# Two causal attentions with transposed scores, the row maximum as spare operand rows, and part of the probabilities in f16 halves

**Profile.** One profiled execution on the slowest core, in us unless ns is written; L12 is line 12 of the kernel. 1 busy time (PEld: TensorE's weight loads), 2 busy tenths in 40 slices (PEclk: granted clock), 3 DMA queues, 4 the chain that ended last, 5 costly groups with the idle time before them and its releaser, 6 DMA issues. The chain is left out here.

```text
span 1817.4 us, 27427 instructions
## 1 busy us (share of the span) xinstructions
PE 1530.0 (84%) x9332; PEld 1198.5 (66%) x9332; DVE 1030.9 (57%) x2283; ACT 770.6 (42%) x1782; POOL 182.1 (10%) x566
## 2 busy tenths in 40 slices
PE   5577779989876857767799999999969999999967
PEld 3454457763545724445578888888857888878756
DVE  5678655557575658898456666666653333323334
ACT  3677533325313336676244333433334333333323
POOL 0000000000253000000000000000003333333110
PEclk9899889979796876797699999999988999999998
DMA  7211021100000012110221111111020000000000
GB/s 237 83 56 51 20 84 48 59 1 1 1 1 1 0 49 80 46 46 35 87 73 63 56 56 55 55 55 55 1 116 1 1 1 1 0 0 1 1 1 24
DMA packets 32453, 72.61 MB, mean 40 GB/s; under 512 B 3555, under 2 KB 14179, under 8 KB 30581
## 3 DMA queue, kind: packets, MB, share of 16 engines
q1 hardware_dynamic: 32372, 71.57, 11.2%
HBM read 64.15 MB, written 7.41 MB: 39 GB/s over the span
## 5 line engine op out<-in xcount | busy, mean ns | idle before, releaser
L723 PE MATMUL bank<-layer_experts_x_parts,yer_experts_weight_parts 128*128 128x512 f32 (+1 forms) x1584 | 388.7, 395 | 2.4 <-ACT layer_experts_work L774 2.4
L723 PEld LDWEIGHTS bank<-layer_experts_x_parts,yer_experts_weight_parts 128*128 128x128 f32 (+1 forms) x1584 | 278.9, 182 | 72.2 <-ACT layer_experts_work L774 3.0
L736 PEld LDWEIGHTS bank<-yer_experts_weight_parts,yer_experts_hidden_parts 128*128 128x128 f32 (+1 forms) x1584 | 205.7, 190 | 21.8 <-DVE yer_experts_hidden_parts L850 6.9
L736 PE MATMUL bank<-yer_experts_weight_parts,yer_experts_hidden_parts 128*128 128x256 f32 (+1 forms) x1584 | 212.3, 283 | 5.6 <-DVE yer_experts_hidden_parts L850 5.6
L357 PE MATMUL bank<-ident,layer_attention_work 128*128 128x128 f32 x640 | 147.0, 336 | 82.4 <-DVE layer_attention_work L476 52.9
L838 DVE TENSOR_TENSOR layer_experts_work<-bank,layer_experts_work 128x512 f32<-128x512 f32 (+1 forms) x132 | 91.1, 690 | 184.2 <-ACT layer_experts_work L782 184.2
L357 PEld LDWEIGHTS bank<-ident,layer_attention_work 128*128 128x128 f32 x640 | 81.5, 162 | 147.6 <-ACT layer_attention_work L420 71.6
L782 ACT ACTIVATE layer_experts_work<-bank 128x512 f32<-128x512 f32 (+1 forms) x132 | 78.7, 596 | 185.5 <-PE bank L723 185.5
L430 ACT ACTIVATE layer_attention_work<-bank 128x128 f16<-128x128 f32 (+3 forms) x256 | 112.0, 437 | 94.4 <-PE bank L367 93.5
L790 ACT ACTIVATE yer_experts_hidden_parts<-layer_experts_work 128x512 fp32r<-128x512 f32 (+1 forms) x132 | 83.5, 633 | 155.1 <-DVE layer_experts_work L843 155.1
L470 DVE TENSOR_REDUCE layer_attention_work<-bank 128x1 f32<-128x128 f32 (+3 forms) x256 | 125.0, 488 | 41.4 <-PE bank L350 36.2
(11 more groups left out here) (289 smaller groups left out, 2246.1 us busy)
## 6 DMA issues: line engine op xcount, KB each, us to landing
layer_experts_ring<-in_l_gu SPq DMA_DIRECT2D x10, 1280.0 KB, 5.8
layer_attention_big<-qk_parts SPq DMA_DIRECT2D x128, 96.0 KB
layer_experts_combine_b<-combine_weights SPq DMA_DIRECT2D x18, 512.0 KB, 3.8
layer_experts_ring<-in_l_down SPq DMA_DIRECT2D x10, 640.0 KB, 7.1
qk_parts<-layer_attention_big SPq DMA_DIRECT2D x8, 768.0 KB, 6.3
layer_attention_big<-qk_parts SPq DMA_DIRECT2D x64, 64.0 KB
layer_experts_ring<-in_l_gu SPq DMA_DIRECT2D x8, 352.0 KB, 4.2
layer_attention_wq<-in_l_wq SPq DMA_DIRECT2D x1, 2048.0 KB, 9.8
```

Of the source, the lines that this page charges most:

```text
L723: last = pe.matmul(c.bank[2 * (k % 2) + m][0:rows, :], split_weights(ch, 0, a)[:, kk, m, :], x_parts[:, b, kk, half * 512:(half + 1) * 512 ...
L736: last = pe.matmul(Y[t // 2][:, (t % 2) * D:(t % 2 + 1) * D], hidden_parts[0:rows, a, k % 2, q * P:(q + 1) * P], split_weights(k // 2, 1, ...
```

**Old kernel.**

- time, median of 3 runs: 1813.69 us (1812.26 to 1820.58)
- span of the profiled execution: 1817.4 us
- TensorE matmul busy: 1530.0 us, 84%
- TensorE weight load busy: 1198.5 us, 66%
- VectorE busy: 1030.9 us, 57%
- ScalarE busy: 770.6 us, 42%
- GpSimd busy: 182.1 us, 10%
- instructions: 27427

**Reference program.**

```python
x = x + _L0_attn_ref(_layernorm(x), Wq, Wk, Wv, Wo, bo)      # first attention
...                                                          # experts, scan, mlp
x = x + _L2_attn_ref(_layernorm(x), w_q, w_k_down, w_v_down, q_to_latent, v_up, w_out)   # third attention
...                                                          # experts, attention, mlp
# first:
scores = jnp.where(causal, jnp.einsum('bhqd,bhkd->bhqk', q, k), -jnp.inf)
attn = jax.nn.softmax(scores * scale, axis=-1)
ctx = jnp.einsum('bhqk,bhkd->bqhd', attn, v)
# third, with q_latent (64 wide) and one latent_k for all heads:
raw = jnp.einsum('bthl,bsl->bhts', q_latent, latent_k) / jnp.sqrt(jnp.float32(l))
logits = jnp.where(causal, raw, -jnp.inf)
logits = jnp.where(band & causal, raw * (1.0 + RA_ALPHA), logits)   # band: |t - s| < 64
ctx = jnp.einsum('bhts,bshd->bthd', jax.nn.softmax(logits, axis=-1), V)
```

**Modification.** The scores are made twice. Once with the queries on partitions, for the maximum alone; 8 query tiles are packed in 5 banks a head. GpSimd cuts the negated maxima into three bf16 parts, TensorE turns them into three rows, and ScalarE (third) or VectorE (first) puts them on partitions 96 to 98 of the queries' operand, where the keys' operand holds ones. The second time keys are on partitions, again 5 banks a head, and the product adds the shift by these rows; the exponential then writes probabilities already turned. In the third, near the diagonal the band product comes between, so there the shift is added by matmuls of its own. In 3 of 5 banks the probabilities are cut into f16 halves (ScalarE and GpSimd), in the other 2 they go into the matmul as float32 with a whole V of 17 columns, the last being ones, which gives the row sum. Operands have 96 rows (6 products, not 8) and 4 slots; loops are written out. The buffers are the part's own (the shared ones are no longer taken, and the latents have their own). Lines taken out stand in the listing above and are left out here, as are buffers, constants and the unchanged projections.

```diff
 def attention(nc, c, name, q_chunks, k_chunks, v_chunks, w_out, scale, before, bias, band, extra_loads):
...
+    SLOTS_HEADS = 4
...
+    own = lambda n, shape, dt=F32: c.part_sb(n, shape, dt)
+    VW = HD + 1
+    PACKS = 5
+    TOTAL = PACKS * NH
+    SHIFT = 96
+    ROWS_SHIFTED = SHIFT + PARTS3
...
+    parts = [[own(f"parts{a}{m}", [P, PARTS3, TOK], BF16) for m in range(DC)] for a in range(2)]
...
+    probs = own("probs", [P, 3, SEQ])
+    hi, lo = own("hi", [P, 3, SEQ], F16), own("lo", [P, 3, SEQ], F16)
+    shift_parts = own("shift_parts", [P, 2, QTOK, P], BF16)
...
+    ctxT = own("ctxT", [P, 2, D])
...
+    NATURAL, TURNED, CROSS, CTX = c.bank[0:2], c.bank[2], c.bank[3:6], c.bank[6:8]
...
+    NATURAL_PACKS = [[(0, 3, 0)], [(0, 2, 0), (0, 0, 384)], [(1, 3, 0)], [(1, 2, 0), (1, 0, 384)],
+                     [(0, 1, 0), (1, 1, 256)]]
+    CROSS_PACKS = [[(0, 0, 0)], [(0, 1, 0), (0, 3, 384)], [(1, 0, 0)], [(1, 1, 0), (1, 3, 384)],
+                   [(0, 2, 0), (1, 2, 256)]]
+    IN_TWO = [True, False, True, False, True]
+    width = lambda m: SEQ - m * P
+    two_done = lambda g: sum(IN_TWO[j % PACKS] for j in range(g + 1))
+    SHIFT_LAG, CROSS_LAG, FINISH_LAG, VALUES_LAG, CONTEXT_LAG = 5, 7, 8, 11, 17
+    LOW_LAG = (FINISH_LAG if band else CROSS_LAG) + 2
+    STEPS = TOTAL + CONTEXT_LAG
...
+            def load_head(h):
+                slot, at = h % SLOTS_HEADS, 0
+                for i in range(PARTS3):
+                    n = PARTS3 - i
+                    for a in range(2):
+                        all_rows = c.parts_dram[a][:, h * HD:(h + 1) * HD, :]
+                        src = all_rows[0:n] if a == 0 else all_rows[i:i + 1].to_broadcast([n, HD, TOK])
                         sp.dma_start(stacked[at:at + n * HD, slot, a, :], src)\
                             .then_inc(head_loaded[slot], 16)
+                    at += n * HD
...
+        @block.gpsimd
...
+            if band:
+                pool.memset(only_shift, 0.0)
+            link(pool.memset(v_parts, 0.0))
...
+            link(pool.memset(v_parts[:, :, :, 0, HD:VW], 1.0))
+            link(pool.memset(stacked[SHIFT:P, :, :, :], 1.0))
+            if band:
...
+            def shift(h):
+                slot = h % 2
+                at = lambda i: shift_parts[:, slot, :, SHIFT + i]
+                pool.wait_ge(s["max_done"], PACKS * (h + 1))
+                if h >= 2:
+                    pool.wait_ge(s["shift_turned"], 2 * h - 2)
+                link(pool.tensor_copy(at(0), negmax[:, slot, :]))
+                link(pool.tensor_tensor(shift_rest[:, 0, :], negmax[:, slot, :], at(0), ALU.subtract))
+                link(pool.tensor_copy(at(1), shift_rest[:, 0, :]))
+                link(pool.tensor_tensor(shift_rest[:, 1, :], shift_rest[:, 0, :], at(1), ALU.subtract))
+                pool.tensor_copy(at(2), shift_rest[:, 1, :]).then_inc(s["shift_ready"], 1)
+            def low(g):
+                pool.wait_ge(s["hi_ready"], two_done(g))
+                if g >= 3:
+                    pool.wait_ge(s["pv_done"], g - 2)
+                pool.tensor_tensor(lo[:, g % 3, :], probs[:, g % 3, :], hi[:, g % 3, :], ALU.subtract)\
+                    .then_inc(s["lo_ready"], 1)
+            for t in range(STEPS):
+                if t >= PACKS - 1 and t % PACKS == PACKS - 1 and t // PACKS < NH:
+                    shift(t // PACKS)
+                g = t - LOW_LAG
+                if 0 <= g < TOTAL and IN_TWO[g % PACKS]:
+                    low(g)
...
+            def natural(t):
+                h, p = divmod(t, PACKS)
+                slot, S = h % SLOTS_HEADS, NATURAL[t % 2]
+                if p == 0:
+                    pe.wait_ge(head_loaded[slot], 96 * (h // SLOTS_HEADS) + 96)
+                if t >= 2:
+                    pe.wait_ge(s["max_done"], t - 1)
+                for n, (b, i, at) in enumerate(NATURAL_PACKS[p]):
+                    q0, wide = b * SEQ + i * P, (i + 1) * P
+                    pe.matmul(S[:, at:at + wide], stacked[0:SHIFT, slot, 0, q0:q0 + P],
+                              stacked[0:SHIFT, slot, 1, b * SEQ:b * SEQ + wide],
+                              start=(n == 0), stop=False, skip_group_check=True)
+                    last = pe.matmul(S[:, at + i * P:at + wide], c.identb, c.causal, start=False,
+                                     stop=True, skip_group_check=True)
+                last.then_inc(s["natural_done"], 1)
+            def turn_shift(h, b):
+                pe.wait_ge(s["shift_ready"], h + 1)
+                if h or b:
+                    pe.wait_ge(s["shift_placed"], 2 * h + b)
+                for i in range(SEQT):
+                    last = pe.matmul(TURNED[:, i * P:(i + 1) * P], shift_parts[:, h % 2, b * SEQT + i, :],
+                                     c.identb, start=True, stop=True)
+                last.then_inc(s["shift_turned"], 1)
+            def cross(g):
+                h, p = divmod(g, PACKS)
+                slot, S = h % SLOTS_HEADS, CROSS[g % 3]
+                pe.wait_ge(s["shift_placed"], 2 * h + (1 if p < 2 else 2))
+                if g >= 3:
+                    pe.wait_ge(s["probs_ready"], g - 2)
+                first = True
+                for b, m, at in CROSS_PACKS[p]:
+                    k0, q0, wide = b * SEQ + m * P, b * SEQ + m * P, width(m)
+                    far = min(NEAR, wide) if band else 0
+                    if far < wide:
+                        pe.matmul(S[:, at + far:at + wide], stacked[0:ROWS_SHIFTED, slot, 1, k0:k0 + P],
+                                  stacked[0:ROWS_SHIFTED, slot, 0, q0 + far:q0 + wide],
+                                  start=first, stop=False, skip_group_check=True)
+                        first = False
+                    if far:
+                        pe.matmul(S[:, at:at + far], stacked[0:SHIFT, slot, 1, k0:k0 + P],
+                                  stacked[0:SHIFT, slot, 0, q0:q0 + far],
+                                  start=first, stop=False, skip_group_check=True)
+                        first = False
+                    last = pe.matmul(S[:, at:at + P], c.identb, causalT, start=False, stop=True,
+                                     skip_group_check=True)
+                last.then_inc(s["cross_done"], 1)
+            def shift_near(g):
+                h, p = divmod(g, PACKS)
+                slot, S = h % SLOTS_HEADS, CROSS[g % 3]
+                pe.wait_ge(s["banded"], g + 1)
+                for b, m, at in CROSS_PACKS[p]:
+                    q0, near = b * SEQ + m * P, min(NEAR, width(m))
+                    last = pe.matmul(S[:, at:at + near], only_shift[0:ROWS_SHIFTED, :],
+                                     stacked[0:ROWS_SHIFTED, slot, 0, q0:q0 + near],
+                                     start=False, stop=True, skip_group_check=True)
+                last.then_inc(s["cross_shifted"], 1)
+            def values(g):
+                h, p = divmod(g, PACKS)
+                pe.wait_ge(s["probs_ready"], g + 1)
+                if IN_TWO[p]:
+                    pe.wait_ge(s["lo_ready"], two_done(g))
+                if p == 0 and h >= 2:
+                    pe.wait_ge(s["ctx_ready"], h - 1)
+                first = p == 0
+                for b, m, at in CROSS_PACKS[p]:
+                    for i in range(m, SEQT):
+                        cols = slice(at + (i - m) * P, at + (i - m + 1) * P)
+                        to = (b * SEQT + i) * PARTS3 * VW
+                        if IN_TWO[p]:
+                            for half in (hi, lo):
+                                last = pe.matmul(CTX[h % 2][:, to:to + PARTS3 * VW], half[:, g % 3, cols],
+                                                 v_parts[:, b * SEQT + m, h, :, :], start=first,
+                                                 stop=False, skip_group_check=True)
+                                first = False
+                        else:
+                            last = pe.matmul(CTX[h % 2][:, to:to + VW], probs[:, g % 3, cols],
+                                             v_whole[:, b * SEQT + m, h, :], start=False,
+                                             stop=False, skip_group_check=True)
                 last.then_inc(s["pv_done"], 1)
+            for t in range(STEPS):
+                if t < TOTAL:
+                    natural(t)
+                h, b = divmod(t - SHIFT_LAG, PACKS)
+                if b < BATCH and 0 <= h < NH:
+                    turn_shift(h, b)
+                if 0 <= t - CROSS_LAG < TOTAL:
+                    cross(t - CROSS_LAG)
+                if band and 0 <= t - FINISH_LAG < TOTAL:
+                    shift_near(t - FINISH_LAG)
+                if 0 <= t - VALUES_LAG < TOTAL:
+                    values(t - VALUES_LAG)
...
+        def place_shift(copy, h, b):
+            copy(stacked[SHIFT:ROWS_SHIFTED, h % SLOTS_HEADS, 0, b * SEQ:(b + 1) * SEQ],
+                 TURNED[SHIFT:ROWS_SHIFTED, :]).then_inc(s["shift_placed"], 1)
...
...
+            def exp(g):
```

(127 more changed lines are left out.)

95 lines of the change are left out of this document (39 added, 56 removed).

**Predicted.** TensorE was taken to bound the first loop and VectorE the third. Savings of 28 us in the first and 6 in the third, sum 34, gave 1780 us, range 1748 to 1808.

**Outcome.** Slower: a run takes 1.9% more time than it did.

The changed kernel took 1848.43 us (median of 4 runs, 1845.44 to 1856.96) against 1812.97 us before: 1.0187 of its time, 95% interval 1.015 to 1.0223. It is slower by 35 us. The profiled execution grew by 28.9 us, from 1817.4 to 1846.3 us.

A forecast was written before the change was run, and what follows sets the result against it.

The forecast's parts named there:

- TensorE near 7.1 us a head, 7.9 us the head, in the first loop: First loop: TensorE stays near 7.1 us a head and becomes the bound; 7.9 us a head saves 38 us, 28 after filling.
- The third loop bound by VectorE, 10.2 us a head: Third loop: VectorE's 10.1 us a head loses about 1; 10.2 a head saves 14 us, less 8 for filling: 6.
- Work moved to GpSimd, which stands idle, costs nothing: Both loops: idle GpSimd takes three subtractions of 1.04 us and five small steps, some 5 us a head.
- Filling and draining 10 and 8 us: Longer filling, draining and extra copies of V cost some 10 us in the first loop; filling costs 8 in the third.
- The wait for operand rows goes: First loop: TensorE's 16.3 us of waiting for the next head's operand rows should go, rows coming three heads ahead.
- Values: eight float32 matmuls a head: Both loops, per head: of 40 f16 value matmuls 24 stay and 8 become float32; no time given for them.
- The way to slower that was named: Both loops: if shift and band hand-overs do not hide, 11.5 us a head, 20 us of filling, about 1845 us; slower 0.08.

**Why the prediction was wrong.**

The prediction was 1780 us, 34 below the kernel before; the measured time was 1848, 35 above it. **Main cause:** TensorE stands idle at a place where it waits for the row maxima that GpSimd cuts into three parts, 1.65 us in eight of the 16 heads of the first attention and 1.23 us in nearly every head of the third, because the program turns them only one bank of scores after the last maximum is found. With that wait the first loop ran at a granted clock of 0.71, where the kernel before had 0.88. With every later stage put off by one more step, and nothing else changed, the kernel took 1798.1 us, 50 less. **Second cause:** 18 us of memsets on GpSimd at the head of each attention hold up VectorE's normalising. With these held back alone it took 1829.2 us, 19 less. With both removed it took 1774.5 us, 6 below the forecast. That this is so near is in part chance: the forecast had 52 us off the heads and 18 on for filling, and in that run's profile it was 69 us off the heads and 33 on.

- *TensorE near 7.1 us a head, 7.9 us the head, in the first loop.* This is the step that failed most, by the clock. The price was carried over from a loop that ran at a granted clock of 0.88. The loop after ran at 0.71 and 9.14 us a head: at 2.4 GHz a head took 7.9 us, just the forecast, with TensorE busy for 6.3; at 1.2 GHz, where TensorE was busy 10.00 of 10 us, 11.1. With the wait filled by seven matmuls a head that nothing reads, the clock stood at 1.00 and a head took 7.4 us over 15 (7.8 in the steady part); with it taken away by the later step, 0.96 and 7.05 us. Of 31.4 us over 15 heads, 25.6 came with the fill alone, so most of what the wait cost was not its length but the clock. But the wait by itself does not set the clock: with no float32 value matmuls it stayed (1.5 us in nearly every head) and the clock was 0.87, and the kernel before had 0.88 with TensorE idle for almost a third of its loop. The low level of 0.71 came with the wait and the float32 matmuls together.
- *The third loop bound by VectorE, 10.2 us a head.* It took 10.68, and 9.59 with the later step. VectorE's work fell further than forecast, from 10.1 us a head to 8.3 where about 9.1 was counted, and it was busy only 75% of the loop (116.54 of 154.40 us): it had stopped being the bound, and the hand-over of the shift held the loop up. Filling the wait there raised the clock from 0.76 to 0.90 and gave 2 us over 15 heads; taking it away gave 16. In that loop it is above all the length of the wait that counted.
- *Work moved to GpSimd, which stands idle, costs nothing.* The subtractions took 1.15 us, 1.04 being estimated, and TensorE hardly waited for them directly (1.0 us in 150 of the third attention); but in the heads with the 1.65 us one of them stood ahead of the five small steps and put them off by 0.6 to 0.9 us. Another order on GpSimd was not tried. The memsets were not priced at all. The way from the layer's start to its first score bank was 12.6 us longer than before in the third attention and 4.9 in the first, and with the memsets held back it became 15.4 and 6.7 us shorter again. Put alone into the kernel before, on memory that nothing reads, they made it 17 us slower, so it is not the memory or the loads.
- *Filling and draining 10 and 8 us.* They were mis-sized: from the first score bank to the first context it was 13.3 us more in the first attention and 17.0 in the third; the program has 17 steps of lag between the two. This cost remains in the fast version, which still gains.
- *The wait for operand rows goes.* It did, in the steady loop; the wait for the shift took its place.
- *Values: eight float32 matmuls a head.* They were named and not priced. Four blocks of them take 1.0 us of TensorE at 2.4 GHz, the same four blocks in f16 halves 0.2 (eight records that start 25 ns apart). With all banks in halves the kernel took 1825.2 us, 23 less, all of it in the first loop (9.14 to 7.49 us a head), where the clock rose to 0.87 as well; the third got slower (10.68 to 11.13), and there the tensor_tensor that writes each head's context took 1.05 us on VectorE instead of 0.31, beside the added low halves on GpSimd.
- *The way to slower that was named*, hand-overs through GpSimd that do not hide, with 1845 us, had the right mechanism, and was given too small a chance. That its time lies so near the measured 1848 is luck: it had 11.5 us a head in both loops, where 9.14 and 10.68 were measured, 20 us of filling, where it was 30, and no memsets.

The Trainium skill bears on both causes. "SBUF — State Buffer", section "Who interferes with whom", says that a tensor_scalar on VectorE can enter a mode that uses a pair of ports shared with GpSimd, that whichever engine issues first holds it for its whole instruction and the other is fully blocked, and that a tensor_tensor does not contend with a GpSimd instruction that only writes. The traces agree: tensor_scalar ended at 655.92 us beside a memset that ended at 655.90, and the two-input forms kept their 0.17 us beside a memset of 5.53. "TensorE: Matmul & The Clock Gate", section "What's actually happening", says that the throttled state is the default and activity releases the throttle. The filled wait, at 1.00, agrees; the stretch from 160 to 170 us after the change, busy for 10.00 us and granted 0.50, does not fit it.

What stays open: why the low level then lasts through stretches in which TensorE has no gap at all, what part the float32 matmuls have in that, and which part of the later step's 16 us in the third loop is due to its clock (0.76 to 0.81). The layers between the attentions took 410 to 417 us from run to run without any edit to them, and 5.0 of the 28.9 us by which the profiled execution grew lie there; no cause of that was tried.

**What to carry to other kernels.**

Where a small chain on a slow engine feeds a matmul in program order, count the time from the last input to that matmul and put at least that much other work of the waiting engine between them: one more step of lag gave 50 us here, while the wait itself showed as 1.65 us in half the heads of one loop and 1.23 us a head in the other. When work moves between engines, price TensorE's share at both clock levels, and ask whether the new order leaves it an idle stretch in each round, and look at the granted clock after. And place set-up on GpSimd where VectorE is waiting anyway: the same 18 us of memsets cost 19 us beside the normalising, and behind it the way to the first score bank was no longer than before them (37.8 us against 40.6).

**What the hardware showed unexpectedly.**

Adding work to an engine that was busy 90% of the time made the kernel faster: seven 512-wide matmuls a head, read by nothing, took it from 1848.4 to 1817.0 us, the granted clock of the first loop going from 0.71 to 1.00. And a memset whose output no one reads, on an engine that had nothing else to do, delayed instructions of 0.17 us on another engine to 1.48 and 1.73 us, each until the memset's end. A subtraction on GpSimd did the like to a tensor_tensor of VectorE with both inputs in SBUF: its 0.31 us became 1.05 in the mean.
